# Sample weights of a deformable convolution: one multiply from a PSUM bank, or nine, six or four pieces from SBUF

### Which function is being tuned?

```python
def tap(xi, yi, w):
    valid = (xi >= 0) & (xi < Wi) & (yi >= 0) & (yi < Hi)
    idx = jnp.clip(yi, 0, Hi - 1) * Wi + jnp.clip(xi, 0, Wi - 1)
    v = jnp.take_along_axis(flat, idx.reshape(B, 1, -1), axis=2)
    v = v.reshape(B, Cc, *xi.shape[1:])
    return v * (w * valid.astype(img.dtype))[:, None]
...
samp = _grid_sample(img, sg)
mr = mask.reshape(n, H * W, G, P).transpose(0, 2, 1, 3).reshape(n * G, 1, H * W, P)
dout = (samp * mr).sum(-1).reshape(n, G * GC, H * W).transpose(0, 2, 1).reshape(n, H, W, C)
```

### What does the change do?

The PSUM bank and the copy of a tile's weights into it are dropped. In every stage the weights are read from SBUF where they were loaded, and the multiply of a unit is cut into nine instructions of four weights (256 elements a partition), into six of six weights (384 elements) in stage A2, and into four of nine weights (576 elements) in stage L2a. The last image's F1, which had four, gets nine.

```diff
-PARTS = 4
+PARTS = {"L2a": 4, "A2": 6}
...
-        wps = PS[:, 7, 0:PTS * CORNERS]
...
-        APART = ("A1", "A2", "F1", "F2", "L1", "L1 last", "L2a", "L2b")
...
             def __init__(self, unit, turned=None):
                 self.unit, self.turned, self.taken, self.left = unit, turned, {}, []
-                self.apart = True
+                self.part = None
...
                 self.left = []
-                self.apart = part in APART and not (part == "F1" and gi == B - 1)
+                self.part = part
...
             def ended(self, part, gi, turns=PAIRS):
-                self.apart = True
+                self.part = None
...
-                if g == 0:
-                    if stream.apart:
-                        vec.tensor_copy(wps, seg(wt, t * (PTS * CORNERS), PTS * CORNERS)).then_inc(sem("wt_moved"), 1)
-                        dve.wait_ge(sem("wt_moved"), t + (b * TILES + 1))
-                    else:
-                        dve.sem_inc(sem("wt_moved"), 1)
                 dve.wait_ge(sem(f"gathered{g}"), t * (16 * K2) + 16 * K2 * (b * TILES + 1))
-                parts = 1 if stream.apart else PARTS
+                parts = PARTS.get(stream.part, K2)
                 n = K2 * CORNERS // parts
                 for part in range(parts):
                     rg = ring[:, g, part * n * GC:(part + 1) * n * GC].rearrange("p (k c) -> p k c", c=GC)
-                    weights = wps[:, g * n:(g + 1) * n] if stream.apart \
-                        else seg(wt, t * (PTS * CORNERS) + (g * PARTS + part) * n, n)
+                    weights = seg(wt, t * (PTS * CORNERS) + (g * parts + part) * n, n)
                     last = vec.tensor_tensor(rg, rg, weights.unsqueeze(2).to_broadcast([P, n, GC]), ALU.mult)
```

### What did one profiled run look like?

How to read it: one execution, slowest core, us unless ns; L and a number is a source line. 1 busy time by engine, 2 the same in 40 slices (tenths; PEclk the granted TensorE clock), 3 DMA queues, 4 the chain that set the end, 5 groups by cost and what they waited for, 6 DMA issues and landing times.

```text
span 6974.5 us, 44667 instructions
## 1 busy us (share of the span) xinstructions
PE 3705.6 (53%) x11434; PEld 1959.8 (28%) x11434; DVE 5165.6 (74%) x4204; ACT 1074.1 (15%) x1631; POOL 4457.2 (64%) x4677
## 2 busy tenths in 40 slices
PE   7243251451574526644765346526756663396968
PEld 4121121220232204412322124213323431243533
DVE  5879788797788668966877679767877986535546
ACT  2010100101111002211110022111111221112334
POOL 0777777777777777777777777777777777400000
PEclk9576675775787758866987678767878876698989
DMA  4463644644444333465443334654433446311057
GB/s 118 144 169 106 191 142 134 195 127 158 144 131 130 108 108 121 133 240 169 134 125 112 108 116 132 202 185 142 131 118 105 134 153 209 107 36 52 33 183 188
DMA packets 547320, 954.27 MB, mean 137 GB/s; under 512 B 283921, under 2 KB 349457, under 8 KB 531089
## 3 DMA queue, kind: packets, MB, share of 16 engines
q0 software_dynamic: 221184, 604.27, 28.2%
q1 hardware_dynamic: 326032, 348.77, 15.4%
HBM read 792.34 MB, written 160.37 MB: 137 GB/s over the span
## 4 chain that ended last, share of the span: by engine, by line
POOL 47%; issue 21%; PE 13%; DVE 13%; DMA 3%; ACT 1%; SPq 1%; POOLq 0%; DVEq 0%; ACTq 0%
POOL ring L423 47%; PE PS L774 13%; DVE ring L1492 4%; DVE dbuf L1498 2%; DMA ring<-table,idx_stage 1%; DMA img<-d_dram 1%; ACT img L1179 1%; DVE sm L1954 1%; DVE img L1923 0%; DVE sm L1970 0%; DVE sm L1977 0%; DVE stats L2070 0%; DVE img L1981 0%; DVE stats L1556 0%; DMA img<-q_dram 0%
## 5 line engine op out<-in xcount | busy, mean ns | idle before, releaser
L423 POOL DMA_INDIRECT ring<-table,idx_stage x4608 | 4434.6, 962 | 1414.9 <-issue 1372.1
L1498 DVE TENSOR_REDUCE dbuf<-ring 128x64 f32<-128x2304 f32 x512 | 2072.3, 4047 | 30.5 <-DMA d_dram<-dbuf 1.9
L774 PE MATMUL PS<-img,wb_sb 128*128 128x512 f32 (+1 forms) x3328 | 1627.4, 649 | 458.4 <-DVE img L1810 257.4
L1492 DVE TENSOR_TENSOR ring<-ring,PS 128x2304 f32<-128x2304 f32 x480 | 1224.0, 2550 | 622.8 <-DMA ring<-table,idx_stage 611.8
L774 PE MATMUL PS<-img,wa_sb 128*128 (+2 forms) x2848 | 839.2, 626 | 603.7 <-DVE img L1906 224.6
L774 PEld LDWEIGHTS PS<-img,wb_sb 128*128 128x128 f32 x3328 | 684.8, 210 | 1367.5 <-issue 1093.4
L774 PEld LDWEIGHTS PS<-img,wa_sb 128*128 128x128 f32 (+1 forms) x2848 | 366.3, 163 | 1047.0 <-issue 981.8
L466 POOL MEMSET img<- 128x6745 f32 x1 | 5.7, 5721 | 711.4 <-DMA o_dram<-img 711.4
L774 PE MATMUL PS<-sm,params 128*128 128x4 f32 (+2 forms) x42 | 11.2, 341 | 754.4 <-DVE sm L1540 707.0
L1179 ACT ACTIVATE img<-PS,sm 128x512 f32<-128x512 f32 x384 | 247.8, 680 | 1030.0 <-PE PS L774 1030.0
L774 PE MATMUL PS<-wa_sb,cb 128*128 128x108 f32 (+1 forms) x1024 | 239.2, 400 | 312.0 <-DVE cb L1561 248.5
(11 more groups left out here) (206 smaller groups left out, 3335.2 us busy)
## 6 DMA issues: line engine op xcount, KB each, us to landing
ring<-table,idx_stage POOLq DMA_INDIRECT x4608, 2.7
table<-cb SPq DMA_DIRECT2D x64, 512.0 KB, 6.0
img<-y_dram SPq DMA_DIRECT2D x64, 512.0 KB, 6.5
q_dram<-img SPq DMA_DIRECT2D x32, 1024.0 KB, 4.3
img<-q_dram SPq DMA_DIRECT2D x32, 1024.0 KB, 7.1
img<-in_x SPq DMA_DIRECT2D x8, 2048.0 KB, 12.4
y_dram<-cb SPq DMA_DIRECT2D x64, 256.0 KB, 2.2
d_dram<-dbuf SPq DMA_DIRECT2D x128, 128.0 KB
```

The costliest lines, as they stand in the source:

```text
L423: nc.gpsimd.indirect_dma_start(out=ring[:, g, p * CORNERS * GC:(p + 1) * CORNERS * GC], out_offset=None, in_=tab[b], in_offset=bass.Indire ...
L774: return nc.tensor.matmul(o, l, r, start=start, stop=stop, **kw)
L1492: last = vec.tensor_tensor(rg, rg, weights.unsqueeze(2).to_broadcast([P, n, GC]), ALU.mult)
L1498: vec.tensor_reduce(dbuf[:, j, g * GC:(g + 1) * GC], ring[:, g, :].rearrange("p (k c) -> p c k", c=GC), AX_X, ALU.add).then_inc(sem("ring_ ...
```

### How fast was the old version?

| what | value |
|---|---|
| profiled execution, its own time | 6,976.34 us |
| span of its trace | 6,974.5 us |
| VectorE busy | 5,165.6 us (74%), 4,204 instructions |
| GpSimd busy | 4,457.2 us (64%), 4,677 instructions |
| TensorE busy (matmul) | 3,705.6 us (53%) |
| chain that ended last | POOL 47%, issue 21%, PE 13%, DVE 13% |
| VectorE's idle time ahead of the multiply, waiting for gathers | 645.0 us, 196 times |
| gathers begun from 4,800 to 4,900 and from 4,900 to 5,000 us | 80, 80 |
| the same from 4,600 to 4,700 and from 4,700 to 4,800 us (stage with weights in SBUF) | 78, 79 |

### What happened to the run time?

Slower: a run takes 2.3% more time than it did.

The changed kernel takes 7,138.18 us (median of eight runs, 7,127.09 to 7,149.73) against 6,975.14 us for the kernel before in the same runs: 1.0233 times, 95% interval 1.0222 to 1.0244, which is slower by 163 us. The profiled execution took 7,142.17 us, with a span of 7,140.4.

The account below looks back on a forecast made before the run. The prediction took GpSimd's pace through its 4,608 gathers to bound the kernel until the last gather. 6,973 us plus 130 for longer gathers and 10 for VectorE gave 7,113 us, range 7,050 to 7,190.

Parts of the forecast that it names:

- The cause: GpSimd's gathers: they wait while a VectorE piece with both operands in SBUF runs; 130 us for 480 units.
- VectorE's longer work: VectorE's multiplies in pieces: 1.26, 0.77 or 0.45 us more a unit, mostly off the path, 10 us allowed.
- VectorE's time for a unit: VectorE's multiply of one unit: nine pieces 3.81 us, six 3.32, four 3.00, against 2,550 ns with weights in PSUM.
- The wait of gathers: GpSimd's gathers beside pieces from SBUF: 0.27 us longer a unit, 130 us for the 480 units moved from PSUM.
- The 32 units that had read SBUF before: Units whose 128 old pieces already read weights from SBUF: they would hardly change; no size given.
- Shorter pieces should make each wait shorter: Gathers beside pieces from SBUF: shorter waits, but more time in pieces and three gathers touched; 0.27 us a unit taken.
- The way to the other side: Gathers beside 423 ns pieces: pieces end before gathers need memory, gathers keep 0.95 us; 6,965 us; faster given 0.03.

### Why the prediction held, and which of its terms did not

Measured, the kernel went from 6,975.14 to 7,138.18 us; forecast were 7,113 us, 7,050 to 7,190, and slower with a chance of 0.92.

- **The cause, as forecast.** The prediction said that gathers wait while a piece with both operands in SBUF runs. The kernel is slower because of this: GpSimd's gathers wait while a VectorE multiply reads both its operands from SBUF. A unit, below, is one multiply with its nine gathers. The 4,608 gathers take 156.0 us more (962 to 996 ns each), and nothing on GpSimd takes this back, since it goes from one gather to the next. With the same nine, six and four pieces but the weights in PSUM the kernel took 6,980.73 us and its gathers 962 ns again; with one instruction per unit and the weights in SBUF it took 7,723.16 us, though VectorE had less to do. In the traces with weights in SBUF a gather that is held ends some 0.82 us after a piece of the multiply ends. The Trainium skill, in SBUF — State Buffer, section SBUF: two separate sides, states that a VectorE instruction with two SBUF inputs and a GpSimd instruction that reads SBUF exclude each other for the whole instruction. The trace of the single instruction agrees: a gather, whose row names its indices in SBUF (idx_stage) as an input, took 2.46 us in place of 0.95 and ended 0.82 us after the multiply. That it is the read of the indices that waits, no run here shows.
- **VectorE's longer work is mostly off the path: right.** It was priced at 10 us; the pieces from PSUM, which cost VectorE about the same, made the kernel 8 us slower.
- **VectorE's time for a unit: mis-sized.** It was summed from means of single pieces as 3.81, 3.32 and 3.00 us; the runs of nine, six and four pieces take 3.10, 2.91 and 2.76 us, since pieces that follow each other overlap: the mean of one of 256 is 417 ns, but nine take 3.10 us and not 3.75. The timeline of before had shown it, 2.75 us for four pieces of 750 ns. It cost the forecast little, as this term is off the path.
- **The wait of gathers: mis-sized by a fifth.** It was put at 0.27 us a unit for the 480 units that moved from PSUM, 130 us; measured are 156.0, or 0.33 us a unit (0.31 beside nine pieces, 0.50 beside six and 0.46 beside four, of which 0.04 in the mean was there before). A quarter of the loss, 40.6 us, comes from only twenty gathers that were held through the rest of a run of pieces. The four units from which the size was taken had none, and no gather of the kernel before is over 1.85 us.
- **The 32 units that had read SBUF before: they were to hardly change, and got cheaper.** From four pieces to nine their loss fell from 0.39 to 0.19 us each, 6 us in all, which is within the 156.0.
- **"Shorter pieces should make each wait shorter": true only in part.** The loss of a unit is 1.58 us for one instruction, 0.44 for four pieces, 0.31 for nine, and 1.36 for eighteen (7,503.02 us). With eighteen pieces of which every second one read PSUM it was 0.05 us (7,081.67 us). What matters is whether a gather gets in between pieces: beside eighteen from SBUF, 291 of 368 runs held one gather until 0.82 us after the last piece. By the rule of the Trainium skill cited above the hold is that of one instruction; beside runs of short ones it was longer than that, and the measurement decides.
- **The way to the other side did not come about.** It was that pieces of some 420 ns end before a gather needs the memory. In 365 of the 368 units with nine pieces gathers met the pieces, and each of these units lost at least 0.08 us.
- **Left open.** Why most gathers get in between 256-element pieces while nineteen did not, and why beside 128-element pieces one gather in most runs misses every boundary and 77 runs of 368 hold none, isn't known. No run separates the length of a piece from the distance between the starts of two.

### What carries over to other kernels?

Where GpSimd issues DMAs on the path that sets the end, look at every VectorE instruction that runs beside them first by where its two operands lie, and only then by its length: one operand in PSUM kept a multiply of 2.55 us nearly free of charge here (0.04 us a unit), at the price of a 0.3 us copy per four units. If both must lie in SBUF, cut the instruction, but not too finely (nine pieces lost 0.31 us a unit, eighteen 1.36), and measure several cuts; or put instructions that read PSUM between the pieces. Measure the duration of the DMA-issuing instructions themselves: the loss showed in no list of waits, since a longer instruction looks like busy time.

### What did the runs show of the hardware that was not expected?

- Eighteen pieces of 128 elements held a gather as one instruction of 2,304 does, in 291 of 368 runs: it ended 0.82 us after the eighteenth piece, as after the single instruction, and the loss over all 368 was 1.36 against 1.58 us a unit.
- One 128-element piece from PSUM between each two from SBUF, some 0.2 us of VectorE's time, cut that to 0.05 us a unit.
- A piece's mean length says little of its price in a run: pieces of 128, 256 and 576 elements are 284, 417 and 751 ns long, while eighteen, nine and four of them took 3.72, 3.10 and 2.76 us.
